# An attention block between two expert layers: rows kept on chip, one-hot spread, selection products, joined key tiles and unread products

## The chip, the cores and the metric

One Trainium2 chip, all 8 cores, one launch. Each core runs the same program on its own inputs, without talking to the others. The metric is the device time of the slowest core in microseconds (us). TensorE (PE) has two clock levels here, 1.2 and 2.4 GHz; the profile prints the granted clock as a share of the upper one.

## The reference, cut to what matters

```python
x = L0_attn_x                                   # (2, 2048, 256), fp32
x = x + 0.5 * ffn(layernorm(x))                 # first expert layer
x = x + attn(layernorm(x))
x = x + 0.5 * ffn(layernorm(x))                 # second expert layer
...
gates = softmax(x @ Wr.T + br); mask = gates > 0.5
ffn = sum over e of (x @ We[e].T + be[e]) * mask[e]        # 8 experts, 256 -> 256
...
cq = gelu(x @ wq + bq);  q = gelu([cq @ wqc + bqc, rope(x @ wqr + bqr)])   # 16 heads of 16
ckv = gelu(x @ wkv + bkv); k = gelu([ckv @ wkc + bkc, rope(x @ wkr + bkr)]); v = ckv @ wv + bv
out = softmax(causal(q k^T / 4)) v @ wo + bo
```

A token has at most one expert over 0.5, and most have none.

## The kernel before, in words

A core holds one of the two sequences (16 tiles of 128 tokens, `NT`) and owns 32 tokens of every tile, 512 in all (`Q`), whose output it writes. Keys, values and the first expert layer are computed for all 2048 tokens on each of the four cores of a sequence. The engines have one instruction stream each, written by hand and tied by semaphores; what stands first in a stream goes first.

**Router.** DVE normalises `xs` (line 1112), PE turns it (828) and multiplies with the router weights (847), ACT copies between. SP stores the normalised rows to `xn_d` in DRAM. Meanwhile POOL clears the padded query tile `qs` (line 623).

**Choosing.** From the gates DVE forms `sel` (1223), PE counts ranks (899, 901), DVE builds one-hots (1242, 1246), PE multiplies them (908), and DVE writes `idx` (1252): which token stands in which slot of a list of the tokens that have an expert. There are at most 256 of these in this run (two units of 128).

**First expert layer.** POOL gathers the rows of two units from `xn_d` and from x by indirect DMA (635), PE multiplies them with all experts in four chunks of 512 columns (862, split precision: each a sum of high and low parts, six products a chunk), DVE adds what the mask selects (1155, 1159), normalises anew (1200), and POOL scatters the new rows to `xn_d` and `x1_d` (647). Then SP reads the whole of `xs` back (line 516).

**Projections.** For each of four blocks of 512 tokens: PE turns the rows (927), multiplies for the latent `cc` (951), the rotary part (958, 961), the plain part (966, 967) and the values (971). DVE does the rotation (1287 to 1295), ACT the gelus, and ACT and POOL split keys and queries in high and low parts (750, 667). A head's 16 dimensions stand on 48 rows of `ks` and `qs`, as (high, high, low) against (high, low, high). To get them there SP stores the parts to `kq_d` (549) and reads them back in pieces (537, 541), the first eight heads after each block and the last eight at the end. `ones` rows come by DMA too.

**Maxima.** Softmax takes an exact row maximum first: for each of four groups of four heads 40 products of 128 x 512 (939), each read by DVE (1270, 1273); then `m_fold`, a turn on PE (1000), `mrow` (1327), and two small DMAs put minus the maximum on two more rows of `qs` (577). The 40 of group 0 stand ahead of attention, the 120 of groups 1 to 3 are placed among its steps by a planner with costs (`attention_steps`).

**Attention.** For each group and each of the 16 key tiles j: per pair of heads two score products (1010; the query of one head stands over 64 zero rows, so each uses all 128 rows) and two mask products (1014), one exp on ACT for both heads (781), and, two tiles later, four products with the values (1026), one for each head on its own 32 columns of the array. Tile j takes the queries from column 32j to 512.

**Tail.** Output projection, second router and second expert layer for the 512 own tokens (1042 to 1103).

## Time and profile before

| | |
|---|---|
| time, median of 3 runs | 368.78 us (368.41 to 368.79) |
| span of the profiled execution, slowest core (core 1) | 362.6 us |
| spans of the other cores | 355.3 to 361.2 us |
| PE busy | 271.7 us (75%), 1659 products |
| DVE, ACT, POOL busy | 202.9, 119.7, 45.0 us |
| DMA | 30.16 MB, 23324 packets |

The span runs from the first to the last instruction of a core; the time of a run has some 6 us around it. The profiled execution's own time is not printed; its span stands 6.2 us under the median of the runs (368.78 - 362.6).

### The profile page before, as it was taken

To read this page: it belongs to the slowest core of one execution; us is meant where nothing else is said; L and a number is where in the kernel's file an instruction comes from. 1 tells how busy PE (TensorE), PEld (TensorE's weight loads), DVE (VectorE), ACT (ScalarE), POOL (GpSimd) and SP (SyncE) were. 2 spreads that over 40 slices of the span, in tenths; PEclk is the share of its full clock that TensorE was granted. 3 is DMA by queue.
4 is the path that set the end of the run, shared out by engine and by line. 5 is a ranking of instruction groups with operands and counts; after the bars stand their busy time and mean duration, and the time that the engine had idled before them with its cause. 6 is when DMAs were issued, how large, how long until landed. Compare 5 with 4: busy or idle time off the path is not lost.

```text
span 362.6 us, 4717 instructions; the slowest of 8 cores (355.3 to 362.6 us)
## 1 busy us (share of the span) xinstructions
PE 271.7 (75%) x1659; PEld 161.9 (45%) x1659; DVE 202.9 (56%) x502; ACT 119.7 (33%) x211; POOL 45.0 (12%) x66
## 2 busy tenths in 40 slices
PE   0558159207776395739609999999999999998996
PEld 0322147104444252314305557556655664676564
DVE  2980865500632748739805898788888000235785
ACT  0324300003433223000005554654474667752200
POOL 4470050500131113000000020000000000000000
PEclk9987659855996877555557999999999999999999
DMA  6949059855169688699990000000000000000000
GB/s 165 328 166 184 23 86 115 117 122 177 25 204 179 194 183 177 186 158 149 150 149 3 0 0 4 3 0 4 3 0 2 4 1 2 2 2 0 15 16 29
DMA packets 23324, 30.16 MB, mean 83 GB/s; under 512 B 2950, under 2 KB 14734, under 8 KB 23280
## 3 DMA queue, kind: packets, MB, share of 16 engines
q1 hardware_dynamic: 21760, 26.91, 35.9%
q10 hardware_dynamic: 1152, 2.10, 2.6%
q0 software_dynamic: 384, 0.80, 0.7%
q8 instruction: 15, 0.25, 0.3%
q14 instruction: 13, 0.11, 0.1%
HBM read 19.37 MB, written 9.04 MB: 78 GB/s over the span
## 4 chain that ended last, share of the span: by engine, by line
PE 50%; DMA 25%; DVE 12%; SPq 5%; issue 3%; POOL 2%; ACT 2%; DVEq 0%; POOLq 0%
PE psum L1010 12%; DMA kq_d<-part 11%; PE psum L939 11%; PE psum L1026 10%; PE psum L1094 6%; DMA gx<-x_dram,idx 4%; DMA qs<-mrow 3%; DVE xs L1112 3%; DVE pmax L1270 2%; PE psum L1014 2%; DMA ks<-kq_d 2%; DMA xs<-xn_d 2%; SPq L541 2%; SPq L537 2%; DMA xs<-x_dram 2%
## 5 line engine op out<-in xcount | busy, mean ns | idle before, releaser
L781 ACT ACTIVATE prob<-psum 128x1024 f32<-128x1024 f32 (+15 forms) x128 | 75.7, 624 | 102.9 <-PE psum L1014 102.3
L939 PE MATMUL psum<-ks,qs 128*128 128x512 f32 x160 | 78.5, 559 | 19.4 <-DMA ks<-kq_d 8.5
L1270 DVE TENSOR_REDUCE pmax<-psum 128x1 f32<-128x512 f32 x96 | 61.9, 684 | 30.2 <-PE psum L939 29.7
L1010 PE MATMUL psum<-qs,ks 128*128 128x512 f32 (+15 forms) x256 | 60.9, 330 | 12.1 <-DMA qs<-mrow 11.9
L939 PEld LDWEIGHTS psum<-ks,qs 128*128 128x128 f32 x160 | 33.4, 222 | 51.2 <-issue 27.4
L1010 PEld LDWEIGHTS psum<-qs,ks 128*128 128x128 f32 x256 | 43.9, 193 | 25.7 <-DMA qs<-mrow 12.4
L1273 DVE CUSTOM_DVE_ANT_0 unread_max<-psum,mask_q 128x512 f32<-128x512 f32 x64 | 42.3, 685 | 6.8 <-PE psum L939 6.5
L1026 PE MATMUL psum<-prob,vg 128*17 128x512 f32 (+15 forms) x512 | 41.7, 398 | 0.0
L1014 PE MATMUL psum<-mask_right,mask_left 128*128 128x32 bf16 x256 | 27.8, 184 | 0.0
L1287 DVE SCALAR_TENSOR_TENSOR by_cos<-psum,br_s,cos_s 128x512 f32<-128x512 f32 (+1 forms) x8 | 4.4, 551 | 37.5 <-PE psum L958 17.4
L1094 PE MATMUL psum<-wet_r,ks 128*128 128x512 f32 x96 | 25.2, 407 | 0.0
L927 PE MATMUL psum<-ident,xs 128*128 128x128 f32 x32 | 6.3, 364 | 23.3 <-DMA xs<-xn_d 16.7
L1014 PEld LDWEIGHTS psum<-mask_right,mask_left 128*128 128x128 bf16 x256 | 15.0, 99 | 12.4 <-issue 9.4
L667 POOL TENSOR_TENSOR part<-gel,part 128x640 fp32r<-128x640 f32 x8 | 12.5, 1560 | 57.4 <-ACT part L750 57.4
L1094 PEld LDWEIGHTS psum<-wet_r,ks 128*128 128x128 f32 x96 | 17.3, 189 | 4.5 <-issue 0.9
L828 PE MATMUL psum<-ident,xs 128*128 128x128 f32 x32 | 7.0, 389 | 16.4 <-DVE xs L1112 16.4
L674 POOL TENSOR_TENSOR mhl<-nmax,mhl 128x16 f32<-128x16 f32 x4 | 0.9, 221 | 135.0 <-DVE mhl L1321 135.0
L927 PEld LDWEIGHTS psum<-ident,xs 128*128 128x128 f32 x32 | 5.4, 194 | 26.4 <-issue 26.4
L828 PEld LDWEIGHTS psum<-ident,xs 128*128 128x128 f32 x32 | 5.6, 202 | 17.7 <-issue 12.7
L1112 DVE TENSOR_SCALAR xs<-xs,mean_var,rstd 128x256 f32<-128x256 f32 x16 | 12.5, 847 | 0.3 <-POOL rstd L613 0.3
L862 PE MATMUL psum<-wet_r,xh_a 128*128 128x512 f32 x32 | 12.2, 468 | 0.0
L1026 PEld LDWEIGHTS psum<-prob,vg 128*17 128x17 f32 x512 | 8.5, 95 | 8.0 <-ACT prob L781 4.8
(174 smaller groups left out, 302.4 us busy)
## 6 DMA issues: line engine op xcount, KB each, us to landing
kq_d<-part SPq DMA_DIRECT2D x16, 320.0 KB
ks<-kq_d SPq DMA_DIRECT2D x16, 256.0 KB, 7.3
xs<-x_dram SPq DMA_DIRECT2D x4, 512.0 KB, 7.5
wet_s<-wet_dram SPq DMA_DIRECT2D x4, 512.0 KB, 11.6
xn_d<-xs SPq DMA_DIRECT2D x4, 512.0 KB, 7.6
ks<-one_r SPq DMA_DIRECT2D x2, 1024.0 KB, 18.1
xs<-xn_d SPq DMA_DIRECT2D x4, 512.0 KB, 10.2
ks<-kq_d SPq DMA_DIRECT2D x16, 128.0 KB, 8.2
```

Source lines behind the costliest of these rows:

```text
L667: pool.tensor_tensor(part[:, z, 1, :], gel[:, z, :], part[:, z, 0, :].bitcast(F32), ALU.subtract).then_inc(bs["l"], 1)
L781: act.activation(prob[:, (NT * g + j) % NPB, 2 * p:2 * p + 2, c0:Q], psum[:, 2 * p:2 * p + 2, c0:Q], ACT.Exp, scale=SCALE).then_inc(c_exp, 1)
L828: last = pe.transpose(psum[:, 2 * (n % 2) + k, t * P:(t + 1) * P], xn_of(TPB * n + t)[:, k * P:(k + 1) * P], ident[:, :])
L862: last = pe.matmul(psum[:, q % RING, :], x_of(u, x, k), wet_r[:, w, k, c * BLK:(c + 1) * BLK], start=(n == 0), stop=(n == 3 * KT - 1))
L939: pe.matmul(psum[:, slot.bank, :], qs[:, ga, h % 2, a * P:(a + 1) * P], ks[:, ga, c * BLK:(c + 1) * BLK], start=True, stop=True).then_inc( ...
L1010: pe.matmul(psum[:, 2 * p + x, c0:Q], ks[:, ga, j * P:(j + 1) * P], qs[:, ga, x, c0:Q], start=True, stop=False)
L1014: last = pe.matmul(psum[:, 2 * p + x, c0:c0 + OWN], mask_left[:, :], mask_right[:, :], start=False, stop=True)
L1026: last = pe.matmul(psum[h * VW:h * VW + VC, 6, c0:Q], vg[:, j, g * HG + h, :], prob[:, (NT * g + j) % NPB, h, c0:Q], start=(j == 0), stop= ...
L1094: last = pe.matmul(psum[:, q % RING_OWN, :], (xh_e, xl_e)[x][:, k, a * P:(a + 1) * P], wet_r[:, w, k, c * BLK:(c + 1) * BLK], start=(n == ...
L1112: dve.tensor_scalar(xn_of(v), x_of(v), mean_var[:, v, 0:1], rstd[:, v:v + 1], ALU.subtract, ALU.mult).then_inc(f["xn"], 1)
L1270: dve.reduce_max(best, psum[:, slot.bank, :], AX_X).then_inc(c_read, 1)
L1273: dve.tensor_tensor_reduce(out=unread_max[:, slot.n % 2, :], in0=psum[:, slot.bank, :], in1=mask_q[:, :], scale=1.0, scalar=LOWEST, op0=AL ...
```

## The change

1. **Rows on chip.** `xn_d`, `x1_d` and `kq_d` go, with every store, scatter and load of them. The turned rows `xnT` of all 2048 tokens stay in SBUF. The padded `qs` becomes half as large; nothing clears it.
2. **Choosing** builds `at_slot` (16 comparisons of 256 columns on DVE) and multiplies it with three numbers for each token. Only the rows of x are gathered (two gathers); they are normalised on the spot.
3. **One-hot spread.** The change of the chosen rows (new minus old, in high and low parts) is multiplied with `at_token` (a one-hot of 2048 columns for each unit, made by eight DVE comparisons) and added to `xnT`: 32 products of 512 columns and four DVE additions. The own rows get theirs by 16 products of 256 columns.
4. **Selection products.** The projections run in five rounds: round 0 makes the queries of all own tokens, rounds 1 to 4 the keys and values of a block. Gelu parts are put on their 48 rows by 16 products a round with a 0/1 matrix `select`, and ACT copies them to `qs` or `ks` (four copies of 128 x 1024), adding the ones row. All 40 maxima of group 0 are placed in rounds 1 to 4 by `block_steps`.
5. **Joined key tiles.** In groups 0 to 2 tile j shares a PSUM bank and an exp with tile 16 - j, whose widths add up to 512: nine units instead of 16. Group 3 keeps single tiles.
6. **Half the rows.** Maxima, scores and masks use 64 rows for each head; head e stands on rows 64e to 64e + 63.
7. **Unread products.** PE multiplies the identity with itself 24 times ahead of the router, 12 times behind it and 16 times ahead of the expert products; nothing reads the results. ACT's tables are loaded by one-column activations.

The core of the diff; data loads, semaphores and shapes that follow from it are left out.

```diff
+PAIRED = [(0,)] + [(j, NT - j) for j in range(1, NT // 2)] + [(NT // 2,)]
+UNITS = [PAIRED] * (G - 1) + [[(j,) for j in range(NT)]]
+FIRST_UNIT = [len(UNITS[0]) * g for g in range(G)]
...
+EARLY_A_ROUND = (0, 3, 6, 6, 5)
```

SP's stores and loads of the parts, which go:

```diff
-            for n in range(NBLK):
-                for z in range(2):
-
-                    sp.wait_ge(bs["l"], 2 * n + z + 1)
-                    for r in range(2):
-                        sp.dma_start(kq_d[z * H // 2:(z + 1) * H // 2, r, :, n * KQ:(n + 1) * KQ],
-                                     part[:, z, r, :].bitcast(F32)).then_inc(bs[f"stored{z}"], 16)
```

On PE, the unread products, the spread and the products of the rounds:

```diff
+            def unread(products):
+
+                for _ in range(products):
+                    pe.matmul(psum[:, 7, E:E + P], ident[:, :], ident[:, :], start=True, stop=True)
...
+                if i == 0:
+                    unread(16)
...
+                    if n >= 2:
+                        pe.wait_ge(f["applied"], NBLK * i + n - 1)
+                    for k in range(KT):
+                        for m, (u, of) in enumerate((u, of) for u in range(2) for of in (change_h, change_l)):
+                            last = pe.matmul(psum[:, 2 * (n % 2) + k, :], of[:, u, k * P:(k + 1) * P], at_token[:, u, n * BLK:(n + 1) * BLK],
+                                             start=(m == 0), stop=(m == 3))
...
+                pe.wait_ge(bs["stacked"], count_stacked(c + 1, g))
                 if slot.before is not None:
                     pe.wait_ge(c_read, slot.before + 1)
-                pe.matmul(psum[:, slot.bank, :], qs[:, ga, h % 2, a * P:(a + 1) * P],
-                          ks[:, ga, c * BLK:(c + 1) * BLK], start=True, stop=True).then_inc(c_slot, 1)
...
+                rows = slice(HALF * (h % 2), HALF * (h % 2 + 1))
+                pe.matmul(psum[:, slot.bank, :], qs[rows, ga, a * P:(a + 1) * P],
+                          ks[rows, ga, c * BLK:(c + 1) * BLK], start=True, stop=True).then_inc(c_slot, 1)
...
+                elif e[0] == "sel":
+                    _, r, z, half = e
+                    pe.wait_ge(bs[f"l{z}"], r + 1)
+                    if r == z == half == 0:
+                        pe.wait_ge(ff["owned"], 2)
+                    after(pe, bs["stacked"], count_stacked(r, 2 * z + half) - 1)
+                    for b in range(2):
+                        for low in range(2):
+                            last = pe.matmul(psum[:, 4 + b, :], select[:, int(r > 0), low, 2 * half + b, :], part[:, z, low, :],
+                                             start=(low == 0), stop=(low == 1))
+                    last.then_inc(bs["sel_mm"], 1)
+                elif e[0] == "max":
                     maxima(e)
```

ACT's copies, and PE's scores and masks:

```diff
+                    pairs = slice(4 * z + 2 * half, 4 * z + 2 * half + 2)
+                    if r:
+                        act.activation(ks[:, pairs, (r - 1) * BLK:r * BLK], psum[:, 4:6, :], ACT.Identity, bias=ones_row[:, :]
+                                       ).then_inc(bs["stacked"], 1)
+                    else:
+                        act.copy(qs[:, pairs, :], psum[:, 4:6, :]).then_inc(bs["stacked"], 1)
...
+                    for j, at, c0, w in pieces(unit):
+                        for x in range(2):
+                            rows = slice(HALF * x, HALF * (x + 1))
+                            pe.matmul(psum[:, 2 * p + x, at:at + w], ks[rows, ga, j * P:(j + 1) * P], qs[rows, ga, c0:Q],
+                                      start=(j == unit[0]), stop=False)
                     for x in range(2):
-                        pe.matmul(psum[:, 2 * p + x, c0:Q], ks[:, ga, j * P:(j + 1) * P], qs[:, ga, x, c0:Q],
-                                  start=True, stop=False)
-                    for x in range(2):
-
-                        last = pe.matmul(psum[:, 2 * p + x, c0:c0 + OWN], mask_left[:, :], mask_right[:, :],
-                                         start=False, stop=True)
+                        rows, bank = slice(HALF * x, HALF * (x + 1)), 2 * p + x
+                        if len(unit) == 2:
+                            part_of = psum[:, bank, 0:2 * OWN * unit[0]].rearrange("p (x w) -> p x w", x=2)[:, :, 0:OWN]
+                            bound = mask_right[rows, :].unsqueeze(1).to_broadcast([HALF, 2, OWN])
+                        else:
+                            part_of = psum[:, bank, OWN * unit[0]:OWN * unit[0] + OWN]
+                            bound = mask_right[rows, :]
+                        last = pe.matmul(part_of, mask_left[rows, :], bound, start=False, stop=True)
                     last.then_inc(c_scores, 1)
```

The new order of the steps of the rounds, which PE, DVE, ACT and POOL all follow (`ROUNDS` is 5):

```diff
+    for r in range(ROUNDS):
+        left = EARLY_A_ROUND[r]
+        order.append(("plain", r))
...
+        for z in range(2):
+            for half in range(2):
+                order.append(("sel", r, z, half))
+                if r and z == half == 0:
+                    c = r - 1
+                    open_pairs += [[("max", 0, 2 * p + e, a, c) for e in range(2)] for a in range(c, QT) for p in range(PAIRS)]
+                else:
+                    left = pair(left)
+                if z == half == 0 and r + 1 < ROUNDS:
+                    order.append(("rot", r + 1))
+                    left = pair(left)
+        if r + 1 < ROUNDS:
+            order.append(("rope", r + 1))
```

PE's order in the projections before, one block (`xs` turned, `wcq_s` latent, `wr_s` rotary, `wc_s` plain, `wv_s` values), at the third block, and behind the last block all maxima of group 0:

```order
L951 MATMUL psum<-xnT,wcq_s 128x512 x2
L927 MATMUL psum<-ident,xs 128x128 x8
L958 MATMUL psum<-xnT,wr_s 128x512 x2
L961 MATMUL psum<-xnT,wr_s 128x128 x2
L966 MATMUL psum<-ccT,wc_s 128x512
L967 MATMUL psum<-ccT,wc_s 128x128
L971 MATMUL psum<-wv_s,ccT 128x256 x4
L939 MATMUL psum<-ks,qs 128x512 x4
```

And now, the end of round 1 and round 2 (`part,select` are selection products, `ks,qs` maxima):

```order
L956 MATMUL psum<-part,select 128x512 x4
L939 MATMUL psum<-ccT,wc_s 128x512
L944 MATMUL psum<-wv_s,ccT 128x256 x4
L914 MATMUL psum<-ks,qs 128x512 x2
L927 MATMUL psum<-xnT,wcq_s 64x512 x2
L914 MATMUL psum<-ks,qs 128x512 x2
L956 MATMUL psum<-part,select 128x512 x4
L934 MATMUL psum<-xnT,wr_s 128x512 x2
L914 MATMUL psum<-ks,qs 128x512 x2
```

The turning products are gone, and pairs of maxima stand between the selection products, where 40 stood behind the blocks.

PE's order in attention before, group 0, tiles 3 and 4 (`ks,qs` at 939 a maximum, at 1010 the scores):

```order
L1010 MATMUL psum<-qs,ks 128x416 x2
L1014 MATMUL psum<-mask_right,mask_left 128x32 x2
L939 MATMUL psum<-ks,qs 128x512
L1010 MATMUL psum<-qs,ks 128x384 x2
L1014 MATMUL psum<-mask_right,mask_left 128x32 x2
L939 MATMUL psum<-ks,qs 128x512
L1026 MATMUL psum<-prob,vg 17x448 x4
```

And now, group 0, the unit of tiles 3 and 13 and the next:

```order
L996 MATMUL psum<-qs,ks 128x416 x2
L996 MATMUL psum<-qs,ks 128x96 x2
L1006 MATMUL psum<-mask_right,mask_left 128x2x32 x2
L914 MATMUL psum<-ks,qs 128x512 x2
L996 MATMUL psum<-qs,ks 128x384 x2
L996 MATMUL psum<-qs,ks 128x128 x2
L1006 MATMUL psum<-mask_right,mask_left 128x2x32 x2
L914 MATMUL psum<-ks,qs 128x512
L1018 MATMUL psum<-prob,vg 17x448 x4
L1018 MATMUL psum<-prob,vg 17x64 x4
```

Each unit fills 512 columns of a bank, and four to five maxima stand in it where three stood at a tile.

## Rows read from the trace of the kernel before

**Rows 1.** Windows by stage, core 1: us, busy by engine, granted clock, DMA share, GB/s.
```profile
66.00:82.00 16.00, 0.00 (x0) 0.00 (x0) 2.55 (x8) 0.00 (x0) 2.78 (x4) 0.61 0.68 127
...
98.00:126.00 28.00, 17.01 (x62) 10.94 (x62) 12.01 (x25) 9.36 (x14) 6.14 (x4) 0.84 0.75 192
...
160.00:178.00 18.00, 17.06 (x32) 8.35 (x32) 16.65 (x42) 0.00 (x0) 0.22 (x1) 0.50 1.13 150
178.00:190.00 12.00, 0.60 (x1) 0.10 (x1) 1.57 (x5) 0.00 (x0) 0.00 (x0) 0.50 1.01 154
...
228.00:266.00 38.00, 38.00 (x318) 22.97 (x318) 31.75 (x73) 19.74 (x34) 0.22 (x1) 1.00 0.01 2
...
295.00:322.00 27.00, 26.73 (x255) 15.78 (x255) 4.50 (x16) 20.20 (x38) 0.76 (x2) 1.00 0.01 2
322.00:363.00 41.00, 35.18 (x192) 24.36 (x191) 24.94 (x79) 6.75 (x24) 2.29 (x6) 1.00 0.04 14
```

**Rows 2.** Chain of waits, core 1, to the start of attention: start us, us, what.
```profile
17.70 8.45 DVE xs L1112 x4
...
49.72 13.33 DMA gx<-x_dram,idx
...
84.60 1.02 ACT xnT L745
85.67 3.78 PE psum L951 x4
...
97.83 8.41 DMA kq_d<-part
...
178.41 12.03 DMA qs<-mrow
190.48 1.22 PE psum L1010 x2
...
352.70 5.83 PE psum L1094 x24
```

**Rows 3.** Timeline, 0 to 60 us: start us, us, engine, line, operation, tiles, count.
```profile
16.09 1.36 DVE L1112 TENSOR_SCALAR xs<-xs,mean_var,rstd 128x256 f32<-128x256 f32 x4
...
17.61 6.92 POOL L623 MEMSET qs<- 128x8192 f32 x1
...
37.75 0.17 DVE L1223 TENSOR_SCALAR sel<-coef 128x16 bf16<-128x16 f32 x1
...
44.23 0.17 DVE L1252 TENSOR_TENSOR idx<-psum,idx_f 128x16 int32<-128x16 f32 x1
44.33 4.91 DVE L1210 TENSOR_TENSOR wet_r<-wet_s,wet_r 128x512 fp32r<-128x512 f32 x8
...
50.05 0.69 PE L888 MATMUL psum<-ident,gxn 128*128 128x128 f32 x2 [0.86 <-DMA gxn<-xn_d,idx]
```

**Rows 4.** Groups by line and shape: count | busy us, mean ns | idle before.
```profile
L667 POOL TENSOR_TENSOR part<-gel,part 128x640 fp32r<-128x640 f32 x8 | 12.5, 1560 | 57.4 <-ACT part L750 57.4
...
L1291 DVE SCALAR_TENSOR_TENSOR by_sin<-psum,br_s,sin_s 64x512 f32<-64x512 f32 x8 | 6.0, 750 | 0.3
...
L1301 DVE TENSOR_TENSOR vg<-psum,bv_s 128x256 f32<-128x256 f32 x16 | 5.6, 413 | 0.0
...
L763 ACT ACTIVATE gel<-psum,bc_s 128x512 f32<-128x512 f32 x4 | 2.8, 688 | 10.1 <-PE psum L966 10.1
```

**Rows 5.** Timeline of attention, group 0, 199 to 208 us.
```profile
202.92 1.88 DVE L1270 TENSOR_REDUCE pmax<-psum 128x1 f32<-128x512 f32 x3
...
203.11 0.51 PE L1010 MATMUL psum<-qs,ks 128*128 128x384 f32 x2
...
203.52 0.47 PE L939 MATMUL psum<-ks,qs 128*128 128x512 f32 x1
```

**Rows 6.** Timeline of attention, group 3, 299 to 304 us.
```profile
299.55 1.05 PE L1026 MATMUL psum<-prob,vg 128*17 128x512 f32 x8
...
300.53 0.66 PE L1035 MATMUL psum<-ident,osb 128*128 128x128 f32 x4
```

More of the change, by code:

```diff
@@ L65, in after, with pieces, width @@
         eng.wait_ge(sem, n)
+def pieces(unit):
+    return [(unit[0], OWN * unit[0], OWN * unit[0], Q - OWN * unit[0])] + [(j, 0, OWN * j, Q - OWN * j) for j in unit[1:]]
+def width(unit):
+    return sum(w for _, _, _, w in pieces(unit))
 def max_steps(g, tiles):
@@ L389, in build_program @@
         re = semaphores("re", ROUTER)
-        EXPERTS = ("gathered0", "gathered1", "fetched0", "fetched1", "mask", "turned", "high", "low", "chunk", "mask_turned", "maskT", "y", "stats", "mean",
-                   "var", "rstd", "xn2", "scattered", "moved")
+        EXPERTS = ("shift", "at_slot", "told", "token", "idx", "expert", "fetched0", "fetched1", "mask", "mask_turned", "maskT", "bias", "stats", "mean",
+                   "var", "rstd", "xn", "turned", "high", "low", "at_token", "at_own", "even", "chunk", "sum", "x2", "stats2", "mean2", "var2",
+                   "rstd2", "xn2", "change", "change_h", "change_l", "share", "share_h", "share_l", "spread", "applied", "own", "owned")
         ff = semaphores("ff", EXPERTS)
-        fs = semaphores("fs", EXPERTS)
         fe = semaphores("fe", ("mask", "high", "low", "chunk", "mask_turned", "maskT", "y"))
@@ new lines, in inverse_root @@
+            def inverse_root(f, var, root, mv, dst, n, count):
+                w = dst.shape[-1]
+                pool.wait_ge(count[0], count[1])
+                pool.tensor_tensor(dst, mv, eps_s[:, 0:w], ALU.add).then_inc(f[var], 1)
+                pool.wait_ge(f[var], n + 1)
+                pool.tensor_tensor(dst, dst, neg_half[:, 0:w], ALU.pow).then_inc(f[root], 1)
+            for n in range(NBLK):
+                t = slice(TPB * n, TPB * n + TPB)
+                inverse_root(ra, "var", "rstd", mean_var[:, t, 1], rstd[:, t], n, (ra["mean"], TPB * n + TPB))
@@ new lines, in _ @@
+            chosen_pool(ff, 0)
+            with pool.If(more_than_fast(pool)):
+                pool.wait_ge(ff["share_l"], 2)
+                for i in range(1, PASSES):
+                    chosen_pool(ff, i)
+            pool.wait_ge(s_w, 16 * WEIGHTS)
+            pool.wait_ge(ff["owned"], 2)
+            with pool.If(more_than_fast(pool)):
+                pool.wait_ge(ff["owned"], 2 * PASSES)
+            for a in range(QT):
+                pool.tensor_tensor(x_own[:, a, :], x_own[:, a, :], bo_s[:, :], ALU.add).then_inc(d_x1b, 1)
@@ new lines, in lows @@
+            def lows(z, r):
+                pool.wait_ge(bs[f"h{z}"], r + 1)
+                pool.tensor_tensor(part[:, z, 1, :], gel[:, z, :], part[:, z, 0, :].bitcast(F32), ALU.subtract).then_inc(bs[f"l{z}"], 1)
+            for e in BLOCK_STEPS:
+                if e[0] == "rot":
+                    r = e[1]
+                    pool.wait_ge(bs["by"], BY * r + BY)
+                    pool.tensor_tensor(by_cos[:, :], by_cos[:, :], by_sin[:, :], ALU.add).then_inc(bs["added"], 1)
+                elif e[0] == "plain":
+                    lows(0, e[1])
+                elif e[0] == "rope":
+                    lows(1, e[1])
@@ L883, in chosen_units @@
-            def chosen_units(f, units):
-                def turn(u):
-                    pe.wait_ge(f[f"gathered{u % 2}"], 16 * (u // 2 + 1))
-                    after(pe, f["y"], Y * (u - 1))
-                    for k in range(KT):
-                        last = pe.transpose(psum[:, 6 + u % 2, k * P:(k + 1) * P], gxn[:, u % 2, k * P:(k + 1) * P], ident[:, :])
-                    last.then_inc(f["turned"], 1)
-                experts_tensor(f, units, turn, lambda u, x, k: (xh_a, xl_a)[x][:, u % 2, k, :], lambda u: (f["low"], u + 1))
@@ L893, in _, with turn @@
             pe.wait_ge(s_const, CONSTS)
             pe.wait_ge(s_router, 32)
[L895 removed]
+            def turn(n):
+                pe.wait_ge(ra["xn"], TPB * n + TPB)
+                after(pe, ra["xnT"], n - 1)
+                for k in range(KT):
+                    for t in range(TPB):
+                        last = pe.transpose(psum[:, 2 * (n % 2) + k, t * P:(t + 1) * P],
+                                            xs[:, TPB * n + t, k * P:(k + 1) * P], ident[:, :])
+                last.then_inc(ra["turned"], 1)
@@ new lines, in _ @@
+            unread(24)
+            turn(0)
+            for n in range(NBLK):
+                if n + 1 < NBLK:
+                    turn(n + 1)
+                pe.wait_ge(ra["xnT"], n + 1)
+                after(pe, ra["biased"], n - 1)
+                for k in range(KT):
+                    last = pe.matmul(psum[0:NE, 4 + n % 2, :], wrt_s[:, k, :], xnT[:, k, n * BLK:(n + 1) * BLK],
+                                     start=(k == 0), stop=(k == KT - 1))
+                last.then_inc(ra["logitT"], 1)
+                if n:
+                    back(n - 1)
@@ L915, in _ @@
[L915 to L928 removed]
+            pe.wait_ge(s_later, LATER)
```

1054 lines of the change are left out of this document (495 added, 559 removed).

## Prediction

> **What bounds the kernel now.** I read the windows by stage first, then the chain of waits, then the timeline at the places where an engine stands still. The windows [rows 1] split the span in two. Up to 190.48 us, where the first score product starts [rows 2], no engine is the bound: from 66 to 82 us PE does nothing and DVE 2.55 us of work, while DMA is 68% busy; from 98 to 126 PE works 17.01 of 28 us. From 228 on PE is busy all of the time, 38.00 of 38 us, with DVE at 31.75. The chain [rows 2] says what fills the first half: a transfer of 13.33 us behind the gather, 8.41 for one block's parts to DRAM (one of four such steps), and 12.03 for the two small row-maximum transfers, which land late because DMA is 101% busy with earlier ones [rows 1]. So 190 us go by before attention, 131.5 in attention (190.48 to 322), 41 in the tail.
>
> The sum is made against the profiled execution: span 362.6 us, and 6.2 us around it up to the median of 368.8.
>
> **Router.** The last four normalisations take 8.45 us, four like them 1.36 [rows 2, 3]; POOL's 6.92 us memset of `qs` starts beside them [rows 3] and goes. That is 7.1 us. The PE chain behind it is not longer than before; the first unread set may give it half a microsecond. I take 7.6 us, so `sel` stands at 30.2 instead of 37.8.
>
> **Choosing.** From `sel` to `idx` 6.6 us pass (37.75 to 44.40) [rows 3]. Now: rank products and their read 1.0 (estimate), 16 comparisons, 0.7 for the rest. No row has such a comparison. The lower bound is the 0.17 us of the 16-column operation at 37.75, the upper a quarter of 1.36, 0.34 [rows 3]; I take 0.2, as the data are bf16 and most of a short operation is fixed. 3.2 + 1.7 = 4.9, a gain of 1.7 (bounds -0.5 to 2.2). `idx` stands at 35.1.
>
> **Chosen rows.** Before, 41.3 us from `idx` to the first latent product (44.4 to 85.67) [rows 2, 3]. Now, counted from `idx`: the second gather is there after 5.6, as at 50.05, and DVE's eight low parts (4.91) lie beside it [rows 3]; statistics, root, normalising, turning and splitting 3.2 (eight operations of about 0.4): 8.8. Then DVE adds the bias (0.9) and makes `at_token`: eight comparisons of 512 columns, twice the 0.34 of 256 [rows 3], say 0.6 each, 4.8: 14.5. PE fills its four banks meanwhile (four chunks of six products at 0.24 [rows 2]) and then waits. DVE's 16 sums at 0.41 [rows 4] and PE's last four chunks interleave: 8.6, to 23.1. Root, normalising, difference, high and low part of two units: 3.7, to 26.8. The spread is 32 products: 0.243 each at the upper clock (5.83 / 24) [rows 2], 7.8, double at the lower. PE has then waited about 5 us, and in such stretches the clock was 0.61 [rows 1]; I take 9.7. The last addition and the own rows add 1.8. Sum 38.3, a gain of only 3.0 (bounds -4 to 7).
> By the trace a one-source DVE operation in SBUF handles fewer than one fp32 column a cycle at 0.34 us for 256. The Trainium skill, VectorE: DVE Perf Modes, section Side-by-side, says such fp32 operations run two columns a cycle. By that rule `at_token` would take 2.7 instead of 4.8 us and the sum would be 2 us lower; [rows 3] speak against it for the two-scalar form.
>
> **Rounds.** Before 104.8 us (85.67 to 190.48) [rows 2]; no DMA is left in this path. PE per round: latent and rotary 1.9 each (3.78 for two products at the lower clock, half at the upper [rows 2]), plain 0.9, values 1.9, 16 selection products 3.9, 12 maxima 2.9: 13.4 us. DVE: rotation 3 x 0.75, values 1.7 [rows 4], 12 maxima at 0.63 [rows 5]: 11.5. But the steps form a chain, since one pair of banks serves all selections: two gelus and two splits on ACT at 0.69 (2.8), POOL's low part, 1.56 x 512/640 = 1.25 [rows 4], four groups of four selection products (0.97 each), three copies of 1.02 [rows 2] with nothing beside them, and between the first two groups the rotary product and a pair (2.4): 13.4. A pair behind the rotary step waits until DVE has rotated, 1.0 more where all six pairs are placed. So round 0 16.6 (the queries' whole latency, nothing to overlap), then 13.4, 14.4, 14.4, 12.0, and 2.6 for the last two pairs: 73.4. Fold, turn, `mrow` and its DMA on empty queues: 6 (estimate; the 12.03 is the upper end). 79.4, a gain of 25.4 (bounds 10 to 36: rounds 2 us shorter or 3 longer).
>
> **Attention.** DVE has 108 of the 120 maxima left at 1.88 / 3 = 0.63: 68; folds, `mrow` and turns 5. DVE was busy 84% where PE was full [rows 1]; now PE has less to do, so 93%: 79 us (bounds 73 and 88). On PE a unit costs 0.98 for the values (299.55 to 300.53 [rows 6]), scores 0.9, masks 0.3, 4.8 maxima at 0.2 to 0.3: 3.1 if the two halves of the rows work side by side, 3.9 if not; 22 units 68 or 86. That they do is not in the trace for rows, but it is for columns: eight records of 512 columns (four fp32 products) end in 0.98 [rows 6]. The 4.5 units behind the last maximum are ACT's: 2 x 1.02 plus gaps, 10. Group 3 took 27 with ACT 20.2 busy [rows 1]; scores side by side save 3.5: 23.5. Sum 112.5, a gain of 19 (bounds 8 to 27).
>
> **Tail.** Same steps, 41 us, PE busy 35.2 [rows 1]: nothing.
>
> **Sum.** 362.6 - 7.6 - 1.7 - 3.0 - 25.4 - 19.0 = 305.9; plus 6.2: **312 us**.
>
> **Rivals.**
> A, the rounds run partly at the lower clock. For: 98 to 126 had 0.84 with PE 61% busy, and 160 to 178, when one maximum came every 0.6 us, 0.50 [rows 1]. Against: a round holds 13.4 us of products in 14.4. At the lower level for a third of it, 4 us a round: **328**.
> B, PE changes between 64-row products and those on all rows or on 32 columns, and that empties the array, or the halves do not overlap. Price: a value step of 512 columns takes 0.98, where each of its products streams 512 fp32 columns, 0.94 by the latent product, so a change is below 0.05 to 0.1; 40 changes in the rounds add 4, and no overlap adds 7 to attention and 3.5 to group 3, less what is hidden: **321**. The Trainium skill, TensorEngine Tiling (Array Packing), section Key Properties, says that changing the tiling mode drains TensorE and that tiles run independently; the first speaks against this change, the second for it.
> C, the unread products do not raise the clock, or stand in the way (the change not doing what it says). At the lower level the first set (0.47 each, 11) ends 4 us after the first rows are ready, the second 2 after `sel`: **318**.
> D, it goes better: attention at DVE's 73 and a round at 12 us: **298**.
> E, slower than before: products on half the rows do not count for the clock, and attention runs at 0.50, as 160 to 178 did. Score, value, mask and maximum columns are 87 us at the upper level; at the lower 174, over 112.5 by 61: **374**, above 368.8 from about 57 us on, that is if nearly all of attention runs low. Against it: in group 3, where values, scores and masks run without maxima, the clock stayed at 1.00 [rows 1].
>
> **How the numbers follow.** Forecast 0.42, A 0.20, B 0.13, C 0.08, D 0.15, E 0.02. Predicted time 312 us. The range 297 to 330 takes in D to A. Under 0.2% (0.7 us) a measurement of this kernel tells no difference. Only E is slower and nothing lies near zero: faster 0.97, same 0.01, slower 0.02.
>
> **What would show it.** In the new profile: first score product near 153 us; POOL and DMA absent from the chain behind the gather; the five rounds 12 to 17 us each, with PE waiting for ACT's copies; DVE over 90% in groups 0 to 2; group 3 near 24 us; tail 41. It is wrong if PE is full in groups 0 to 2 (B), if the rounds show a clock under 0.8 (A), or if the first latent product starts later than 78.

## The result, and the profile after

The changed kernel takes 343.23 us (median of four runs, 341.90 to 344.94) against 368.78: ratio 0.930, 95% interval 0.926 to 0.934. It is faster by 7%, where 312 us and 15% were forecast, and lies outside the range of 297 to 330. The profiled execution of the changed kernel has a span of 341.0 us on its slowest core, core 0, and 342.7 us in all. Some executions of any kernel here are slower, with a lower granted clock on the cores of one die (one of the four of the changed kernel, and one of 345.4 us in e2 beside three of 325.1 to 325.8); the conclusions rest on the others.

The first lines of the page, then the cores' spans:

```profile
span 341.0 us, 4922 instructions; the slowest of 8 cores (330.2 to 341.0 us)
PE 293.8 (86%) x1777; PEld 172.3 (51%) x1777; DVE 201.4 (59%) x518; ACT 133.6 (39%) x191; POOL 50.0 (15%) x90
PEclk9899599599958559579755599999999999979999
PE 70%; DVE 11%; issue 9%; ACT 5%; DMA 3%; POOL 1%; SPq 1%; DVEq 0%; ACTq 0%
```

```profile
core 0: 341.0 us, clock 0.858
core 1: 331.6 us, clock 0.884
core 2: 330.2 us, clock 0.882
```

DMA has left the middle of the chain, as forecast. In the row PEclk ten of the twelve slices from the 12th to the 23rd (8.5 us each) lie under 9; these are the rounds and the stretch behind them. The windows of core 0 by stage (us, then the busy time of each engine, granted clock, DMA share, GB/s), which answer to [rows 1]:

```profile
98.00:120.00 22.00, 19.70 (x43) 9.85 (x42) 7.67 (x17) 8.15 (x11) 3.77 (x3) 0.66 0.07 25
120.00:142.00 22.00, 19.59 (x46) 9.44 (x45) 10.89 (x20) 6.57 (x8) 3.77 (x3) 0.66 0.00 0
142.00:165.00 23.00, 19.22 (x58) 10.12 (x56) 14.09 (x32) 9.63 (x13) 5.72 (x5) 0.86 0.00 1
165.00:178.00 13.00, 9.93 (x22) 5.50 (x22) 3.28 (x8) 3.57 (x4) 0.58 (x1) 0.52 0.00 1
178.00:190.00 12.00, 10.10 (x27) 4.91 (x26) 10.99 (x33) 2.50 (x4) 0.22 (x1) 0.50 0.01 1
210.00:250.00 40.00, 37.43 (x375) 20.61 (x375) 37.06 (x95) 22.86 (x25) 0.44 (x2) 1.00 0.01 3
```

TensorE is 89% busy in the rounds and the clock is 0.66: a row of the page that says "busy" can hide that the work takes up to twice its time. Core 1 shows where the clock is lost. Its TensorE timeline (start, us, engine, line, operation, in brackets the idle time before and what ended it):

```profile
104.72 1.07 PE L914 MATMUL psum<-ks,qs 64*128 64x512 f32 x2 [1.72 <-DVE pmax L1287]
105.72 1.19 PE L956 MATMUL psum<-part,select 128*128 128x512 f32 x4
...
115.74 1.88 PE L934 MATMUL psum<-xnT,wr_s 128*128 128x512 f32 x4
117.54 0.50 PE L914 MATMUL psum<-ks,qs 64*128 64x512 f32 x2
117.97 1.21 PE L956 MATMUL psum<-part,select 128*128 128x512 f32 x4
120.89 1.36 PE L914 MATMUL psum<-ks,qs 64*128 64x512 f32 x2 [1.71 <-DVE pmax L1284]
122.19 2.07 PE L956 MATMUL psum<-part,select 128*128 128x512 f32 x4
124.19 0.79 PE L914 MATMUL psum<-ks,qs 64*128 64x512 f32 x2
125.56 2.04 PE L956 MATMUL psum<-part,select 128*128 128x512 f32 x4 [0.57 <-ACT ks L744]
```

The same four selection products take 1.21 us ahead of the wait for VectorE (the upper level, 2.4 GHz) and 2.07 behind it (the lower, 1.2 GHz). This pair of maxima needs a bank whose reader on VectorE is queued behind the rotation. The forecast knew the wait (1.0 us a round) and charged only its length. Once at the lower level, TensorE is busy nearly all the time and yet stays there: core 1's next `cc` product comes at 133.80, and two windows of the same core have

```profile
121.30:138.30 17.00, 16.30 (x33) 7.93 (x33) 6.82 (x18) 5.35 (x7) 2.59 (x3) 0.50 0.00 0
145.20:189.40 44.20, 39.29 (x116) 21.62 (x115) 25.69 (x65) 15.65 (x18) 2.75 (x3) 0.50 0.00 1
```

The wait does not always do it. The first two lines of the timeline are the same wait one round earlier, and the selection products behind it still take 1.19 us. Each core has three such waits of 1.71 to 1.73 us, in rounds 1 to 3. On every core the four selection products behind two of the three take 2.07 to 2.08 us, and those behind the third 1.19 to 1.21. Which two it is differs: on core 0 the wait that ends at 156.03 leaves the clock at the upper level.

Stage by stage on core 0, from rows of its timeline:

| stage | forecast | measured |
|---|---|---|
| `sel` | at 30.2 | at 31.64 |
| to `idx` | 4.9 | 4.79 |
| to the first latent product | 38.3 | 41.62 |
| to the first score product | 79.4 | 110.54 |
| attention and tail | 153.5 | 152.4 |

The spans differ by 341.0 - 305.9 = 35.1 us, and 31.1 of it are the stretch to the first score product: it was to become 25.4 us shorter than before and is 5.7 longer (110.5 for 104.8).

Around the span the forecast added 6.2 us, the median of the runs less the span of one execution. That term was wrong. Every execution on record of the kernel before that lists its cores takes 1.7 to 1.9 us more than its slowest core's span (368.74 with 367.0, for example), and so does the changed kernel (342.74 with 341.0). The profiled execution before was a short one, of some 364.3 us by that measure (an estimate). So 4.5 us of the miss are hidden by luck: 312 + 35.1 - 4.5 = 342.7.

### The profile page after: what moved, and what is told of

Read it like the earlier page. It is cut to its first block, busy times and chain, and to the rows that moved or that the text cites. A ratio compares the mean times of both kernels' runs of the same rounds, so it can differ in the third digit from the quotient of the medians.

```text
span 341.0 us, 4922 instructions; the slowest of 8 cores (330.2 to 341.0 us)
## 1 busy us (share of the span) xinstructions
PE 293.8 (86%) x1777; PEld 172.3 (51%) x1777; DVE 201.4 (59%) x518; ACT 133.6 (39%) x191; POOL 50.0 (15%) x90
## 4 chain that ended last, share of the span: by engine, by line
PE 70%; DVE 11%; issue 9%; ACT 5%; DMA 3%; POOL 1%; SPq 1%; DVEq 0%; ACTq 0%
PE psum L914 12%; PE psum L1018 9%; PE psum L956 8%; PE psum L1086 7%; PE psum L996 5%; PE psum L873 3%; PE psum L883 3%; PE psum L944 3%; DMA xs<-x_dram 3%; PE psum L927 3%; PE psum L829 2%; PE psum L819 2%; DVE pmax L1284 2%; ACT ks L744 2%; DVE by_sin L1302 2%
## 5 line engine op out<-in xcount | busy, mean ns | idle before, releaser
L914 PE MATMUL psum<-ks,qs 64*128 64x512 f32 x160 | 67.9, 562 | 11.8 <-DVE pmax L1284 5.4
L914 PEld LDWEIGHTS psum<-ks,qs 64*128 64x128 f32 x160 | 27.4, 214 | 41.4 <-issue 30.2
L996 PE MATMUL psum<-qs,ks 64*128 64x32 f32 (+15 forms) x256 | 42.2, 338 | 0.9 <-ACT prob L757 0.8
L956 PE MATMUL psum<-part,select 128*128 128x512 f32 x80 | 31.9, 534 | 9.9 <-ACT ks L744 4.5
L996 PEld LDWEIGHTS psum<-qs,ks 64*128 64x128 f32 x256 | 27.0, 194 | 11.3 <-ACT prob L757 6.7
L744 ACT ACTIVATE ks<-psum,ones_row 128x1024 fp32r<-128x1024 f32 x16 | 17.8, 1113 | 35.7 <-PE psum L956 35.7
L956 PEld LDWEIGHTS psum<-part,select 128*128 128x128 f32 x80 | 18.0, 248 | 21.6 <-issue 14.5
L1006 PE MATMUL psum<-mask_right,mask_left 64*128 64x32 bf16 (+1 forms) x172 | 22.3, 196 | 0.0
L1086 PEld LDWEIGHTS psum<-wet_r,ks 128*128 128x128 f32 x96 | 17.9, 195 | 4.7 <-issue 0.9
L819 PE MATMUL psum<-ident 128*128 128x128 f32 x104 | 15.5, 320 | 4.7 <-DMA br_s<-br_dram 4.7
L1018 PEld LDWEIGHTS psum<-prob,vg 128*17 128x17 f32 x512 | 10.7, 96 | 14.4 <-issue 12.6
L819 PEld LDWEIGHTS psum<-ident 128*128 128x128 f32 x104 | 15.0, 233 | 5.3 <-issue 5.3
L1309 DVE TENSOR_TENSOR vg<-psum,bv_s 128x256 f32<-128x256 f32 x16 | 6.0, 420 | 18.4 <-PE psum L944 18.3
```

The source lines that it names most:

```text
L744: act.activation(ks[:, pairs, (r - 1) * BLK:r * BLK], psum[:, 4:6, :], ACT.Identity, bias=ones_row[:, :]).then_inc(bs["stacked"], 1)
L819: pe.matmul(psum[:, 7, E:E + P], ident[:, :], ident[:, :], start=True, stop=True)
L914: pe.matmul(psum[:, slot.bank, :], qs[rows, ga, a * P:(a + 1) * P], ks[rows, ga, c * BLK:(c + 1) * BLK], start=True, stop=True).then_inc(c ...
L956: last = pe.matmul(psum[:, 4 + b, :], select[:, int(r > 0), low, 2 * half + b, :], part[:, z, low, :], start=(low == 0), stop=(low == 1))
L996: pe.matmul(psum[:, 2 * p + x, at:at + w], ks[rows, ga, j * P:(j + 1) * P], qs[rows, ga, c0:Q], start=(j == unit[0]), stop=False)
L1006: last = pe.matmul(part_of, mask_left[rows, :], bound, start=False, stop=True)
```

## The experiments

In the text a step from one round's `cc` product to the next is called an interval. Each core has three of them, between its second and fifth `cc` product. In the changed kernel the first is 14.7 us on five cores and 18.0 on three, the second 15.8 on four and 20.7 to 21.9 on four, the third 21.4 to 23.4 on all eight. The experiments ran on three chips; the kernel before took 365.7 us beside e1 to e4, 368.6 beside e5 and e7 to e9, and 368.6 beside the others, so 3 us between kernels of different sets say little.

**e1: without the unread products.** The calls `unread(24)`, `unread(12)` and `unread(16)` are deleted.

> The changed kernel without its three sets of unread products (24, 12 and 16). If they hold TensorE at the upper clock level for what follows (my theory of this part), the first eight turns take 1.9 us instead of 1.04, and the chosen rows' 48 products, 0.23 us each from 46.0 on in the changed kernel, begin at 0.43 to 0.46: the first latent product comes 3 to 6 us later than 78.05, and the whole takes 346 to 349 us against 343.2. If they do nothing but stand in the way (the rival), sel comes at 31 or earlier and the whole takes 341 to 343.

Measured: 344.1 us (341.5 to 350.0) beside 343.2: no difference in the time that these runs can tell. Core 0's timeline:

```profile
11.10 1.94 PE L805 MATMUL psum<-ident,xs 128*128 128x128 f32 x8 [11.10 <-DVE xs L1142]
30.39 0.17 DVE L1175 TENSOR_SCALAR sel<-told 128x16 bf16<-128x16 bf16 x1
44.27 1.22 PE L869 MATMUL psum<-wet_r,xh_a 128*128 128x512 f32 x2
45.29 0.63 PE L869 MATMUL psum<-wet_r,xl_a 128*128 128x512 f32 x1
```

The first turns take 1.94 instead of 1.04 us, and the chunk products begin with 0.43 from start to start instead of 0.23. That far the sets do what my theory said. On core 0 `sel` comes at 30.39, 1.25 us earlier than with the sets, but that is not their doing: the last normalisation ends at 18.33 instead of 19.57, and from there to `sel` this core takes 12.1 us in both kernels. Over the eight cores this step takes 12.5 us in the median without the sets and 10.5 with them, `sel` comes at 31.9 instead of 30.4, and the first latent product at 79.8 instead of 76.5 (75.5 to 76.8 in the ten other profiles of kernels that have the three sets and no more ahead of it). So the sets are worth about 3 us up to there, as my theory said, and nothing shows that they stand in the way. The time of the slowest core hides it, as its rounds differ by more from run to run; the median core's span is 336.6 us without the sets and 334.2 with them (median of three executions each). That the time fell near the rival's 341 to 343 is luck.

**e2: fillers in the waits of the rounds.** Unread products go where TensorE waits for ScalarE's copy.

```diff
                     _, r, z, half = e
+                    if z or half:
+                        after(pe, bs["v"], 2 * r)
+                        unread(4, 2)
                     pe.wait_ge(bs[f"l{z}"], r + 1)
```

> The changed kernel with four more unread products (128 fp32 columns, 0.23 us each at the upper level) ahead of each selection step but the first of a round, where TensorE waits for ScalarE's copy: 15 places, 60 products, 12.8 us of TensorE at the upper level. If the lower clock is what makes the rounds long (my theory), the granted clock from 98 to 165 us rises from 0.66 to 0.9 or more, a round falls from 23 to 15 to 17 us, first latent product to first score from 110.5 to 85 to 95, and the whole to 320 to 330. If the chain through the one pair of banks or the waits for VectorE make them long (the rival), the products fill waits or lie on top: 343 to 356, whatever the clock.

Measured: 325.53 us, 17.7 less than the changed kernel, though TensorE has 12.8 us more to do. Core 0's windows:

```profile
98.00:120.00 22.00, 20.94 (x84) 11.59 (x83) 10.78 (x23) 9.28 (x11) 5.11 (x5) 1.00 0.07 24
120.00:142.00 22.00, 20.07 (x93) 12.50 (x93) 15.76 (x30) 8.60 (x10) 5.03 (x4) 1.00 0.00 1
```

The clock is 1.00 and all 24 intervals are 15.6, 16.7 and 17.2 to 17.3 us. From the first latent to the first score product the longest of the eight cores takes 95.6 instead of 112.6. The clock is the cause of the long rounds; the serial chain and the length of the waits for VectorE are not.

**e3: no early maxima in the rounds.** `EARLY_A_ROUND = (0, 0, 0, 0, 0)`.

> The changed kernel with group 0's 20 pairs of early maxima all behind the last selection step (no pair in a round). If changes between 64-row and 128-row products, or TensorE's wait for VectorE behind the rotary step (1.7 us a round), make the rounds long (two rivals), rounds 1 to 4 fall from 23.0, 22.1 and 15.8 to 14 or less, and the stretch behind them grows from 13 us to 25 (40 maxima at 0.63): the whole 330 to 338. If it is the clock (my theory), TensorE has less to do in a round and stays at the lower level, rounds take 17 to 20 us and the whole comes to 343 to 350.

Measured: 354.20 us. My expectation of the rounds fell. With less work in a round, TensorE kept the upper level better, not worse: three first intervals are 18.0 us, the other 21 lie between 13.7 and 17.0, and on core 0 the second and third are 13.7.

```profile
98.00:120.00 22.00, 16.57 (x53) 8.80 (x52) 6.01 (x10) 11.31 (x13) 5.06 (x4) 1.00 0.07 25
165.00:178.00 13.00, 10.96 (x16) 4.49 (x16) 10.33 (x24) 0.00 (x0) 0.00 (x0) 0.50 0.00 1
```

So neither the busy share (75% here at 1.00, 89% at 0.66 above) nor the waits for ScalarE (two of 1.3 us a round) are what distinguishes the two. What is missing here is the pair with its wait for VectorE. All 40 maxima now stand behind the rounds, and the whole becomes slower by that: the first score comes at 190.6 on core 0. The 13.7 us are also the forecast's chain, 13.4, measured without anything beside it.

**e7 and e12: no pair behind the rotary step.**

```diff
                 if z == half == 0 and r + 1 < ROUNDS:
                     order.append(("rot", r + 1))
-                    left = pair(left)
```

> The changed kernel, but no pair of early maxima is placed behind a round's rotary step, where TensorE waited 1.72 us for VectorE; one pair a round fewer, and they lie behind the last selection step. If this wait is what loses the clock (theory W), the rounds run at 1.00 up to 142 us as in e3_late_maxima, at 14 to 15 us each, and the first score comes 12 to 20 us earlier: 325 to 333. If any maxima between the steps lose it (theory H, products on 64 rows), the clock stays near 0.66 and the whole takes 341 to 347.

> The kernel of e7_no_pair_behind_rotary again, for comparison on the same chip with the three others: 325 to 329 by what it took before.

Measured: 326.87 us, and 326.82 in the repetition (324.5 to 328.0). One deleted line is worth 16.4 us. Nothing was added: in round 1 the pairs take later places, and in rounds 2 and 3 one pair each moves behind the last selection step. Core 0's timeline in round 2 and windows:

```profile
118.74 1.88 PE L933 MATMUL psum<-xnT,wr_s 128*128 128x512 f32 x4
120.19 1.35 PE L955 MATMUL psum<-part,select 128*128 128x512 f32 x4
121.47 0.50 PE L913 MATMUL psum<-ks,qs 64*128 64x512 f32 x2
122.84 1.16 PE L955 MATMUL psum<-part,select 128*128 128x512 f32 x4 [0.87 <-ACT ks L743]
```

```profile
98.00:120.00 22.00, 20.72 (x61) 10.45 (x60) 11.67 (x25) 9.60 (x12) 5.51 (x5) 0.89 0.07 25
120.00:142.00 22.00, 19.45 (x67) 10.37 (x66) 15.72 (x30) 10.93 (x14) 5.08 (x4) 1.00 0.00 0
142.00:165.00 23.00, 16.78 (x42) 8.75 (x40) 12.03 (x33) 8.24 (x10) 2.72 (x3) 0.61 0.00 1
```

The wait for VectorE is gone, 0.87 for ScalarE is left, and the third interval is 14.3 us on all eight cores where it was 21.4 to 23.4. The first interval is still 18.0 on four cores (two in e12), and the last round still falls to the lower level, behind a wait of 1.72 us for POOL (it ends at 145.75) and one of 1.30 for ScalarE (at 148.26).

**e11: only that one wait filled.** The order is the changed kernel's; seven unread products stand ahead of the pair that waits.

```diff
+            last_step = None
             for e in BLOCK_STEPS:
+                if e[0] == "max" and last_step[0] == "sel" and last_step[2:] == (0, 1):
+                    after(pe, bs["v"], 2 * last_step[1])
+                    unread(7, 2)
+                last_step = e
```

> The changed kernel with one edit: seven unread products (128 fp32 columns) ahead of the pair of early maxima behind a round's second selection step, the place where TensorE waited 1.72 us for VectorE, and nowhere else (4 places, 28 products, 6 us of TensorE at the upper level). If this one wait is what loses the clock in rounds 1 to 3 (theory W), those rounds run at the upper level at 15.5 to 16.5 us each and the whole takes 323 to 329. If it takes all the waits together (the rival), the clock falls in the rounds as before and the whole takes 336 to 345.

Measured: 331.68 us (329.1 to 333.6), 11.5 less than the changed kernel; just above the expected range, and well under the rival's. Core 0 (windows):

```profile
98.00:120.00 22.00, 20.52 (x85) 11.98 (x83) 13.81 (x27) 9.71 (x11) 5.04 (x4) 1.00 0.07 24
120.00:142.00 22.00, 19.98 (x77) 11.51 (x78) 14.98 (x30) 10.11 (x12) 3.77 (x3) 1.00 0.00 1
```

It does not hold everywhere. Three cores have a first interval of 18.0, one a second of 19.5, three a third of 17.5 to 17.9. So most of what e2 gained comes with this one wait, and the other waits carry the rest.

**e8 and e9: do products on 64 rows count?** Both are e3 with two unread products of 512 columns in each of the changed kernel's places for a pair; they differ in the rows alone. The real pairs all stay behind the last selection step.

```diff
         if left and open_pairs:
-            order.extend(open_pairs.pop(0))
+            order.extend([("unread", e) for e in range(2)])
             return left - 1
...
+                elif e[0] == "unread":
+                    rows = slice(0, P)                                # e8
+                    rows = slice(HALF * e[1], HALF * (e[1] + 1))      # e9
+                    pe.matmul(psum[:, 6 + e[1], :], select[rows, 0, 0, 0, :], wet_r[rows, 0, 0, 0:BLK], start=True, stop=True)
```

> e3_late_maxima with two unread products of 512 columns on all 128 rows in each place where the changed kernel has a pair of early maxima (the real maxima stay behind the last selection step, so VectorE reads none of them in the rounds). Theory H (products on 64 rows don't hold the clock, those on 128 do): clock 1.00 in the rounds, 14 to 15 us each, 350 to 358 in the whole, like e3. Theory W (the wait for VectorE): the same, since nothing waits. If more products between the steps by themselves make a round long (theory S): rounds of 17 us or more.

> As e8_unread_all_rows, but the unread products use 64 rows each, first the lower then the upper, as the maxima do. Theory H: clock 0.66 from 98 to 142 us, rounds of 18 us or more, 5 us or more longer than e8 in the stretch of the rounds. Theory W and the changes of tiling between 64-row and 128-row products costing nothing: as e8, within 1 us. If such changes cost time at the upper clock (rival B of the prediction), the clock is 1.00 and a round is 1 to 3 us longer than in e8.

Measured: 354.46 us (352.9 and 356.1) and 358.50 (358.1 and 358.9), 4 us apart, between what theories W and H expected. Where the clock held, the intervals are 14.6 and 15.4 us in e8, 14.3 and 14.9 in e9. So changes between 64 and 128 rows make no round longer; with half-row pairs it is 0.3 to 0.5 us shorter. That is not because a change is free. The second pair behind a rotary step, on core 3 of e8 and on core 0 of e9:

```profile
103.37 0.62 PE L961 MATMUL psum<-wet_r,select 128*128 128x512 f32 x2
103.49 0.50 PE L961 MATMUL psum<-wet_r,select 64*128 64x512 f32 x2
```

It starts 3.11 us behind the first rotary product (100.26) in e8 and 3.36 behind it (100.13) in e9, although the two products of a half-row pair start together and should save the 0.23 us of one. Three changes lie between, so one costs about 0.16 us (an estimate: (3.36 - 3.11 + 0.23) / 3), no less than the 0.1 that rival B took. In the rounds it vanishes in the waits for ScalarE. Four of 24 intervals fell in e8, all of them the first; eight in e9, four of them the third (18.5 us), with waits of 0.86 us for ScalarE and none for VectorE. That is against the strict form of theory W (that the wait for VectorE alone loses the clock) and not enough for theory H, by which all intervals would have fallen. Whether half-row products hold the clock less well, or merely leave TensorE idle a little longer, is open.

**e6: half the fillers.** As e2, with `unread(2, 2)`.

> e2_fill_rounds with two unread products instead of four at each of its 15 places. If the 13 us of unread products of e2 partly lay on the path (a round of e2 took 16.7 to 17.3 us where 14.3 are possible) and half of them still holds the clock: rounds of 15.5 to 16, the whole 320 to 324. If half is too little: some rounds at the lower level, 328 to 340.

Measured: 325.78 us, the same as e2 and between the two expected ranges. The intervals are 15.1, 16.3 and 16.8 us on cores where the clock held, half a microsecond less each; but on four cores the third is 17.9 to 18.1. What fewer fillers save, some cores lose again.

**e5: fillers everywhere.** e2 with `unread(24)` ahead of the spread, four ahead of the last round's first selection step, and `unread(2, 2)` ahead of every step from the last selection step to the first score.

> e2_fill_rounds with more unread products at three further places: 24 ahead of the spread (TensorE idle for 6.5 us there), four ahead of the last round's first selection step, and two ahead of each maximum behind the last selection step and of each step up to the first score. If waits of TensorE cost the clock there too (my theory), the spread's first 14 products take 0.23 instead of 0.43 us (3 us less), the last round and the maxima behind it run at the upper level, and the whole takes 318 to 323 against 325.5. If they stand in the way or the end of the rounds hangs on VectorE's maxima alone (the rival), 324 to 330.

Measured: 333.90 us, 8 slower than e2 with a higher mean clock (0.963 against 0.957 on core 0), and above both expected ranges. Rows of core 0's timeline for its two faults:

```profile
59.70 5.65 PE L819 MATMUL psum<-ident 128*128 128x128 f32 x48
66.36 0.50 PE L885 MATMUL psum<-at_token,change_h 128*128 128x512 f32 x1 [1.01 <-DVE change_l L1269]
...
77.55 0.61 PE L933 MATMUL psum<-xnT,wcq_s 128*64 128x512 f32 x1 [1.54 <-issue]
80.51 2.72 PE L933 MATMUL psum<-xnT,wcq_s 128*64 128x512 f32 x3 [2.35 <-issue]
...
178.94 0.49 PE L916 MATMUL psum<-ks,qs 64*128 64x512 f32 x1
179.36 0.71 PE L819 MATMUL psum<-ident 128*128 128x128 f32 x4
180.00 0.49 PE L916 MATMUL psum<-ks,qs 64*128 64x512 f32 x1
```

The spread does run at the upper level from its first product, as expected. But TensorE then stands still twice, for nothing that the profile shows, in front of the latent product, 3.9 us together against 1.8 in the changed kernel, and the next products are at the lower level; the second `cc` product comes 10.7 us behind the first instead of 5.6. And behind the rounds a maximum comes every 1.07 us, because two fillers (0.64) stand between maxima that VectorE reads in 0.6: from the fifth `cc` product to the first score core 0 takes 45.4 us instead of 38.0.

**e4: key tiles one by one.** `UNITS = [[(j,) for j in range(NT)]] * G`.

> The changed kernel with key tiles one by one in all groups (16 units of scores, exponential and values a group instead of 9; same columns, 7 x 2 more masks and 14 more exponentials a group). If VectorE's maxima pace groups 0 to 2 (busy 92 to 93% there), the joined tiles are worth little: 2 to 8 us more in the whole. If the joined tiles are the gain of attention (the rival), TensorE becomes the bound, with 3.8 us a unit less overlap, and the whole takes 358 to 366.

Measured: 347.30 us (346.0 to 352.2), about 4 more. From the first score product to the last values core 0 takes 118.5 us instead of 113.3. Over the cores it is 115.6 to 119.5 for 112.2 to 113.7. The joined tiles are worth about 5 of the 21 us that attention gained (134.7 us on core 1 before, from 190.5 to 325.2). The maxima that left for the rounds, the queries' smaller overlap and the half-row scores share the rest; that was not taken apart.

**e10: the version that came out.** e7, with fillers only where its clock still fell.

```diff
                     _, r, z, half = e
+                    count = 4 if r in (0, ROUNDS - 1) else 2 if z and not half else 0
+                    if count and (z or half or r == ROUNDS - 1):
+                        after(pe, bs["v"], 2 * r)
+                        unread(count, 2)
                     pe.wait_ge(bs[f"l{z}"], r + 1)
```

> e7_no_pair_behind_rotary (no pair behind the rotary step) with four unread products ahead of the selection steps of the first and of the last round, where its clock still fell, and two ahead of the third selection step in between. By theory W: round 0 falls from 18.0 us on the cores where it was low to 15, the last round runs at the upper level (2 to 3 us less), no core waits for another, and the whole takes 319 to 324 against 326.9. If these products stand in the way: 326 to 330.

Measured: 320.09 us (319.4 to 321.7), ratio to the kernel before 0.872 (0.862 to 0.882), 23 us under the changed kernel. The clock by slices on the slowest core, core 2, from the page:

```profile
PEclk9959959959999999999955999999999999999999
```

All eight cores have intervals of 15.6, 13.9 to 14.0 and 14.3 us, and their spans lie between 313.9 and 318.6. From the first latent to the first score product the median core takes 87.5 us instead of 105.1.

## Why the prediction was wrong

**The rounds** are the step that failed. The forecast put 79.4 us there "13.4 us of products in 14.4" a round, at the upper level, and used that share as the argument against rival A. What failed is the term's clock. From the first latent product to the end of round 0's last selection step, then from each such step to the next, core 0 took 18.3, 21.2, 22.9, 20.1 and 17.1 us, and 10.9 behind the last, for 16.6, 13.4, 14.4, 14.4, 12.0 and 8.6 in the forecast. With the clock held at 1.00 from 80 to 150 us (e10, core 1) the same steps are 18.3, 13.6, 14.3, 14.3, 13.6 and 13.0. So the chain of rounds 1 to 3 was right to 0.2 us, with five pairs where the forecast had six and e3 showing 13.7 without any; round 0, the last round and the stretch behind it (which has four maxima more in e10) were put too short by some 7.7 us together, and the lower level has a part in that only behind the last step, where the clock on that core is 0.72 (150 to 163.2). Where the changed kernel's clock held, an interval with the wait took 15.8 us, as the wait for VectorE is 1.72 us and not 1.0.

Rival A had the mechanism and half of its price: it said 4 us a round and 328 in all, where rounds 1 to 4 lost 5 to 9 us each. It was put as work at the lower level for a third of a round; core 0's windows from 98 to 142 have 0.66, which is two thirds of the time at the lower level, TensorE is busy for 19.6 of 22 us with a round's 13.4 us of products, and is then the bound.

The Trainium skill, TensorE: Matmul & The Clock Gate, section HAM oscillation — how this bites in real kernels, describes a loop whose waits put the clock back in every turn, so that the loss is paid per turn and not once. This trace agrees in kind: on each core the level falls behind two of the three waits for VectorE, and the third interval is long on all eight. The first fall is not where the loss ends, and a wait does not always bring one.

**Chosen rows**, 41.6 us for 38.3. The spread starts 0.7 us late, its first 13 products take 0.43 us from start to start as the clock had fallen in the 6.48 us ahead of them (10.4 instead of 9.7), and own rows and TensorE's pause take 3.7 instead of 1.8. The comparisons cost less than their term:

```profile
32.70 3.23 DVE L1193 TENSOR_SCALAR at_slot<-number_s,rank 128x256 bf16<-128x256 bf16 x16
46.89 3.60 DVE L1225 TENSOR_SCALAR at_token<-number_t,token_of 128x512 fp32r<-128x512 f32 x8
63.94 0.79 PE L883 MATMUL psum<-at_token,change_h 128*128 128x512 f32 x1 [6.48 <-DVE change_l L1256]
```

**Router.** Core 0 has `sel` 1.4 us late, but the median of the eight cores is 30.4 for the forecast's 30.2. On core 0 the unread products raise the clock for the first turns (1.04 us) and it is gone again for the second (1.89 us at 15.13). Rival C (318) fell: by e1 the sets do raise the clock, and `sel` would come 1.5 us later without them.

**Choosing**, 4.79 for 4.9, and **attention with the tail**, 152.4 for 153.5, hold. The pace of the maxima was right: VectorE is 37.06 of 40 us busy from 210 to 250 (93%, as forecast), and core 0's last maximum is issued at about 265.6, 77 us after the first score, for 79. The scores of the two halves do run side by side. Core 0's timeline:

```profile
214.58 0.39 PE L996 MATMUL psum<-qs,ks 64*128 64x288 f32 x4
214.82 0.20 PE L1006 MATMUL psum<-mask_right,mask_left 64*128 64x64 bf16 x2
220.23 0.40 PE L996 MATMUL psum<-qs,ks 64*128 64x512 f32 x2
220.46 0.20 PE L1006 MATMUL psum<-mask_right,mask_left 64*128 64x32 bf16 x2
```

The mask product behind two products of 512 columns starts 0.23 us after them, the time of one [rows 2], and the one behind four of 288 columns 0.24 us after those. So the half of rival B that priced missing overlap fell. Its changes of rows do cost time (e9), but lengthen no round. Rival E fell: on core 0 the clock is 1.00 from 197 to 301 us, where nearly all products but the values are on 64 rows, and 0.50 only in the first 8 us of attention, behind the rounds. Rival D asked for 12 us a round, which no kernel here reached.

## What to carry to other kernels

Where TensorE alternates with other engines, price every stretch at both clock levels first, and trust the upper one only if no wait in it is left open: behind waits of 1.7 us the clock fell in two of three cases here, and a round then took 21 to 23 us for 14 to 16, so the length of such a wait is the smallest part of its price. Moving one pair of products a round away from such a wait gave 16 us, and cheap unread products in the waits that remained gave 7 more; further ones, ahead of the first latent product and where VectorE set the pace, cost 8 together. Look at the granted clock of all cores, since the time is that of the core with the worst luck, and compare a stage over all of them: core 0 alone would give e1 the wrong sign.

## What was not expected of the hardware

- TensorE at 75% busy kept the upper level (e3, 98 to 120 us on core 0), and at 89% busy it had 0.66 in the mean (the changed kernel, same window). Part of that 89% is the lower level's own doing.
- The same program on eight cores splits: in the changed kernel five cores have a first interval of 14.7 us and three of 18.0, with spans from 330.2 to 341.0. With fillers (e2) the three intervals agree within 0.1 us over all eight cores of the profiled execution.
- Waits of one length, 1.71 to 1.73 us, at the same place of three rounds: behind 16 of 24 the clock was at the lower level, behind 8 it was not. What decides it was not tried.
- In front of the first latent product TensorE pauses for 1.5 to 2.1 us with nothing that the profile names, in every changed kernel; with 24 more unread products ahead of the spread (e5) 2.3 to 2.7 more. What it does there was not tried.
